# A mixture-of-experts stage with accumulating output additions and three shared sections ahead of the experts, and a feed-forward stage with doubled buffers

**Profile.** How to read it: one execution, slowest core, us unless ns; L and a number is a source line. 1 busy time by engine, 2 the same in 40 slices (tenths; PEclk the granted TensorE clock), 3 DMA queues, 4 the chain that set the end, 5 groups by cost and what they waited for, 6 DMA issues and landing times. The chain is left out here.

```text
span 784.9 us, 15752 instructions
## 1 busy us (share of the span) xinstructions
PE 660.7 (84%) x5534; PEld 550.3 (70%) x5534; DVE 489.1 (62%) x1333; ACT 348.4 (44%) x975; POOL 270.5 (34%) x280
## 2 busy tenths in 40 slices
PE   5698899999999999997688488999847882999975
PEld 5586778788887878775567356666536881888865
DVE  5679775775767575769576468777677331343353
ACT  2456366565646565655033145556411231443320
POOL 3055466343323333333000263443300771000572
PEclk8999999999999999998679579999956995899998
DMA  9110200000000000000176033443110102241154
GB/s 288 48 62 2 75 2 8 0 7 0 0 7 0 7 0 0 0 1 1 60 197 166 15 80 86 96 94 90 36 55 0 35 17 72 79 116 51 47 76 50
DMA packets 52587, 39.72 MB, mean 51 GB/s; under 512 B 4709, under 2 KB 46699, under 8 KB 52542
## 3 DMA queue, kind: packets, MB, share of 16 engines
q1 hardware_dynamic: 47278, 29.65, 13.7%
q0 software_dynamic: 4688, 8.24, 5.6%
q10 hardware_dynamic: 576, 1.25, 0.4%
HBM read 18.63 MB, written 5.77 MB: 31 GB/s over the span
## 5 line engine op out<-in xcount | busy, mean ns | idle before, releaser
L380 POOL TENSOR_TENSOR probs<-probs,rec 128x1024 f32<-128x1024 f32 x64 | 121.3, 1896 | 219.7 <-DVE rec L821 219.7
L466 ACT ACTIVATE probs<-psS,nmx 128x256 f32<-128x256 f32 x256 | 118.2, 482 | 3.1 <-DVE nmx L812 3.1
L2167 DVE TENSOR_TENSOR m_a<-m_s,m_psU 128x256 f32<-128x256 f32 (+1 forms) x96 | 42.2, 442 | 66.7 <-ACT m_s L1980 66.6
L1980 ACT ACTIVATE m_s<-m_psG 128x256 f32<-128x256 f32 (+1 forms) x96 | 38.6, 402 | 94.4 <-PE m_psU L1892 94.4
L812 DVE TENSOR_REDUCE nmx<-psS 128x4 f32<-128x1024 f32 x64 | 77.6, 1214 | 1.1 <-PE psS L602 1.1
L602 PE MATMUL psS<-k,q 64*128 64x256 f32 x512 | 72.9, 404 | 3.4 <-ACT probs L466 3.4
L613 PE MATMUL psT<-ident,probs 128*128 128x128 f32 x512 | 70.2, 282 | 2.9 <-POOL probs L380 2.9
L613 PEld LDWEIGHTS psT<-ident,probs 128*128 128x128 f32 x512 | 60.2, 146 | 4.8 <-POOL probs L380 4.6
L476 ACT COPY probs<-psT 128x512 f32<-128x512 f32 x64 | 37.5, 586 | 58.7 <-PE psT L613 56.0
L629 PE MATMUL psM<-probs,v 128*64 128x128 f32 x512 | 54.9, 291 | 8.4 <-DVE probs L817 6.5
L1884 POOL DMA_INDIRECT k1T<-expert_out,m_slot x32 | 30.7, 958 | 89.5 <-DMA expert_out<-m_eo 80.0
(11 more groups left out here) (272 smaller groups left out, 1684.9 us busy)
## 6 DMA issues: line engine op xcount, KB each, us to landing
s_kc<-k1T SPq DMA_DIRECT2D x16, 256.0 KB
s_k_blocks<-k1T SPq DMA_DIRECT2D x64, 48.0 KB
s_q_blocks<-s_q1T POOLq DMA_DIRECT2D x64, 48.0 KB, 2.2
sgu_raw<-in_L_ffn_rg SPq DMA_DIRECT2D x8, 256.0 KB, 3.5
sgu_raw<-in_L_ffn_ru SPq DMA_DIRECT2D x8, 256.0 KB, 4.3
rd<-in_L_ffn_rd SPq DMA_DIRECT2D x8, 256.0 KB, 4.9
s_k_blocks<-zeros SPq DMA_DIRECT2D x1, 2048.0 KB, 13.2
s_q_blocks<-zeros SPq DMA_DIRECT2D x1, 2048.0 KB, 9.9
```

Of the source, the lines that this page charges most:

```text
L380: pool.tensor_tensor(part, part, rec[:, unit % 2, :].rearrange("p (h k) -> p h k", k=1).to_broadcast([P, 4, 256]), ALU.mult).then_inc(prob ...
L466: last = act.activation(pr[:, slot, r, i, :], psS[:, unit, r, 256 * i:256 * i + 256], ACT.Exp, bias=nmx[:, unit, h:h + 1], accum_out=total ...
L1980: act.activation(s[:, k % 2, 0:n], psG[:, k % 2, 0:n], ACT.Silu).then_inc(s_ready, 1)
L2167: dve.tensor_tensor(dst, s[:, k % 2, 0:n], psU[:, k % 2, 0:n], ALU.mult).then_inc(a_ready, 1)
```

**Old kernel.**

| what | value |
| --- | --- |
| device time, median of 3 runs | 780.92 us (780.27 to 782.05) |
| profiled execution's own time | 786.68 us |
| its span | 784.9 us |
| feed-forward stage, from its first DVE instruction to the end of its last matmul | 387.4 to 433.7 us |
| mixture, first shared-section matmul to the end | 602.4 to 784.9 us |
| TensorE (PE) busy over the span | 660.7 us (84%) |
| VectorE (DVE), ScalarE (ACT), GpSimd (POOL) busy | 489.1, 348.4, 270.5 us |
| the 32 scatters to `gathered` (L1878) | start 610.0 to 650.0 us, 0.98 us each, 1.28 us apart in the later ones, median 2.2 us from issue to landing |
| the load of `xg` behind them | 652.2 us, 7.51 us |
| the 32 gathers to `k1T` (L1884) | 731.0 to 760.0 us, 0.95 us each |
| TensorE busy in the 10 us from 750, and in the 10 from 760 | 6.41 us, 6.60 us |
| a shared tile (one of 16 in a section), start to start | 1.91 us for two |

**Computes.**

```python
def _L0_ffn_ref(x, ...):            # w1, w2 dequantised; F = 512
    h = layernorm(x) * ln_gamma + ln_beta
    y = silu(h @ w1 + fc1_bias)
    return x + 0.5 * (y @ w2 + fc2_bias)

def _L1_ffn_ref(x, router_w, rg, ru, rd, sg, su, sd):   # T = 2048 tokens, E = 8, K = 2
    capacity = max(int(1.25 * T / E), 1)                # 320
    probs = softmax(rms_normalised(x) @ router_w.T)
    topk_p, topk_i = top_k(probs, K)
    rw = topk_p / sum(topk_p)
    # every expert takes its first `capacity` tokens, in order of token number
    gate = silu(xg @ rg); up = xg @ ru                  # 512 wide, per expert
    eout = (gate * up) @ rd
    routed = zeros.at[dispatch].add(eout * w)           # weight of the token at this expert
    shared = silu(x @ sg) * (x @ su) @ sd               # 1024 wide, all tokens
    return shared + routed
```

**Patch.** In the feed-forward stage `hT`, `y`, `psH` and `psZ` get two halves, used by turns, so that the waits on them go one chunk further back; the transposes, the layer norms and the splits of the next chunk stand earlier in each engine's order, and one small Silu stands at the head of ScalarE's list.

In the mixture, three shared sections run ahead of the experts and one behind them. Each expert owns 384 slots (320 used) in `gathered`, and a row has 131 elements: the token's features, its number, its first choice and the gap of its two logits. `xg` lies in `k1T`, is loaded with three DMAs, and is transposed two experts at a time, within the expert rounds. From the extra columns VectorE makes each slot's weight and token number. ScalarE applies the weight when it reads an expert's result out of PSUM, and GpSimd adds that result straight onto the rows of `out` in DRAM with three accumulating indirect DMAs per expert, one expert after another. `out` is written with `m.x` before that (three quarters of it with the shared part in it), and the last section's shared part is added at the end by two accumulating DMAs. `expert_out`, the 32 gathers and the combining on VectorE are gone.

The feed-forward stage:

```diff
-        hT = sb("f_hT", [P, 2, N], F32R)
-        y = sb("f_y", [P, FT, N])
+        hT = sb("f_hT", [P, 2, 2, N], F32R)
+        y = sb("f_y", [P, 2, FT, N])
-        psH = ctx.enter_context(nc.psum_tensor("psH", [P, N], F32))
+        psH = ctx.enter_context(nc.psum_tensor("psH", [P, 2, N], F32))
         psY = ctx.enter_context(nc.psum_tensor("psY", [P, FT, N], F32))
-        psZ = ctx.enter_context(nc.psum_tensor("psZ", [P, N], F32))
...
-                    at_least(pe, h_copied, c)
+                    at_least(pe, h_copied, c - 1)
...
-                        last = pe.transpose(psH[:, t * P:(t + 1) * P], n2[:, t, :], m.ident[:])
+                        last = pe.transpose(psH[:, c % 2, t * P:(t + 1) * P], n2[:, t, :], m.ident[:])
...
-                    at_least(pe, z_read, c)
+                    at_least(pe, z_read, c - 1)
...
                 transpose_in(0)
+                transpose_in(1)
                 up(0)
-                transpose_in(1)
                 up(1)
+                transpose_in(2)
                 for c in range(CHUNKS - 2):
-                    transpose_in(c + 2)
                     down(c)
                     up(c + 2)
+                    if c == 0:
+                        transpose_in(3)
                 down(CHUNKS - 2)
                 down(CHUNKS - 1)
...
-                        at_least(act, z_full, c)
-                        act.activation(y[:, f, :], psY[:, f, :], ACT.Silu,
+                        at_least(act, z_full, c - 1)
+                        act.activation(y[:, c % 2, f, :], psY[:, f, :], ACT.Silu,
+                act.activation(y[:, 0, 0, 0:1], m.cols[:, 0:1], ACT.Silu)
                 scale_h(0)
                 scale_h(1)
-                for c in range(CHUNKS - 2):
+                silu(0)
+                for c in range(1, CHUNKS - 1):
                     silu(c)
-                    scale_h(c + 2)
-                silu(CHUNKS - 2)
+                    scale_h(c + 1)
                 silu(CHUNKS - 1)
...
-                    at_least(dve, y_full, c * FT)
-                    chain.add(dve.tensor_copy(hT[:, 0, :], h[:])).wait()
-                    dve.tensor_tensor(hT[:, 1, :], h[:], hT[:, 0, :].bitcast(F32), ALU.subtract).then_inc(hT_ready, 1)
+                    at_least(dve, y_full, (c - 1) * FT)
+                    chain.add(dve.tensor_copy(hT[:, c % 2, 0, :], h[:])).wait()
+                    dve.tensor_tensor(hT[:, c % 2, 1, :], h[:], hT[:, c % 2, 0, :].bitcast(F32), ALU.subtract).then_inc(hT_ready, 1)
...
                 layer_norms(0)
+                layer_norms(1)
                 split_h(0)
-                layer_norms(1)
+                split_h(1)
                 late.moments(EARLY, B)
                 late.finish()
-                split_h(1)
...
                 layer_norms(3)
+                split_h(3)
                 residual(0)
-                split_h(3)
                 residual(1)
```

The mixture:

```diff
+ROW = P + 3
...
-    m.slots = E * m.capacity
+    m.stride = -(-m.capacity // P) * P
+    m.slots = E * m.stride
...
-    m.gathered = nc.dram_tensor("gathered", (m.slots, D), F32, kind="Internal").ap()
-    m.expert_out = nc.dram_tensor("expert_out", (m.slots + 1, D), F32, kind="Internal").ap()
+    m.gathered = nc.dram_tensor("gathered", (m.slots, ROW), F32, kind="Internal").ap()
...
-        u = sb("m_u", [P, B, D])
+        u = sb("m_u", [P, B, ROW])
         uT = sb("m_uT", [P, 2, B * P], F32R)
-        xgT_hi = sb("m_xgT_hi", [P, SLOTS], F32R)
-        xgT_lo = sb("m_xgT_lo", [P, SLOTS], F32R)
-        xg = sb("m_xg", [P, ST, D])
+        xgT_hi = sb("m_xgT_hi", [P, E * CAP], F32R)
+        xgT_lo = sb("m_xgT_lo", [P, E * CAP], F32R)
+        xg = m.k1T[:].bitcast(F32).rearrange("p g n -> p (g n)")[:, 0:E * ST * ROW].rearrange("p (e t d) -> p e t d", e=E, t=ST)
...
-        SH_ROUNDS = B * P // N // 4
+        SH_ROUNDS = B * P // N // 2
         EX_ROUNDS = E // 2
+        EARLY_ROUNDS = SH_ROUNDS - 1
+        LATE = 4 * EARLY_ROUNDS
...
-        def sections(engine, body, before_experts=None):
-            for i in range(SH_ROUNDS):
+        def sections(engine, body, before_experts):
+            for i in range(EARLY_ROUNDS):
                 body(Section("shared", i))
-            if before_experts:
-                before_experts()
-            body(Section("expert", 0))
-            with engine.Fori(1, EX_ROUNDS - 1) as i:
-                body(Section("expert", i))
-            body(Section("expert", EX_ROUNDS - 1, last=True))
-            for i in range(SH_ROUNDS):
-                body(Section("shared", i, 1, last=i == SH_ROUNDS - 1))
+            before_experts()
+            for i in range(EX_ROUNDS):
+                body(Section("expert", i, last=i == EX_ROUNDS - 1))
+            body(Section("shared", EARLY_ROUNDS, last=True))
...
+                sp.dma_start(out[LATE:B].rearrange("b s d -> s b d"), m.x[:, LATE:B, :]).then_inc(stored, 16)
+                for g in range(EARLY_ROUNDS - 1):
+                    sp.wait_ge(shared_read, 2 * g + 2)
+                    sp.dma_start(out[4 * g:4 * g + 4].rearrange("b s d -> s b d"), m.x[:, 4 * g:4 * g + 4, :]).then_inc(stored, 16)
                 sp.wait_ge(scattered, 16 * 2 * B)
-                sp.dma_start(xg[:], m.gathered.rearrange("(t p) d -> p t d", p=P)).then_inc(xg_loaded, 16)
+                sp.wait_ge(consts, 5)
+                slots = m.gathered.rearrange("(e t p) d -> p e t d", e=E, p=P)
+                for c, (at, rows) in enumerate(SLOT_TILES):
+                    sp.dma_start(xg[0:rows, :, c, :], slots[0:rows, :, c, :]).then_inc(xg_loaded, 16)
+                g = EARLY_ROUNDS - 1
+                sp.wait_ge(shared_read, 2 * g + 2)
+                sp.dma_start(out[4 * g:4 * g + 4].rearrange("b s d -> s b d"), m.x[:, 4 * g:4 * g + 4, :]).then_inc(stored, 16)
...
-                    for b in range(2):
-                        sp.wait_ge(down_read, i * 2 + (SH_ROUNDS * 2 + b + 1))
-                        whole, (at, rows) = len(SLOT_TILES) - 1, SLOT_TILES[-1]
-                        sp.dma_start(m.expert_out[bass.ds((i * 2 + b) * CAP, at)].rearrange("(t p) d -> p t d", p=P),
-                                     eo[:, b, 0:whole, :]).then_inc(eo_stored[b], 16)
-                        sp.dma_start(m.expert_out[bass.ds((i * 2 + b) * CAP + at, rows)],
-                                     eo[0:rows, b, whole, :]).then_inc(eo_stored[b], 16)
...
-                for g in range(4):
-
-                    sp.wait_ge(combined, g + 1)
-                    sp.dma_start(out[4 * g:4 * g + 4].rearrange("b s d -> s b d"), m.x[:, 4 * g:4 * g + 4, :]).then_inc(stored, 16)
                 sp.wait_ge(stored, 64)
+                sp.wait_ge(added, 16 * len(SLOT_TILES) * E)
+                sp.wait_ge(late_added, 32)
...
+                pool.iota(u[:, :, D], pattern=[[P, B]], base=1, channel_multiplier=1, allow_small_or_imprecise_dtypes=True).then_inc(consts, 1)
+                pool.memset(xg[:, :, ST - 1, :], 0.0).then_inc(consts, 1)
+
...
+                pool.wait_ge(weights_ready, 1)
+                pool.wait_ge(stored, 64)
+                for e in range(E):
+                    pool.wait_ge(expert_read, e + 1)
+                    at_least(pool, added, 16 * len(SLOT_TILES) * e)
+                    for c, (at, rows) in enumerate(SLOT_TILES):
+                        pool.indirect_dma_start(out_rows, bass.IndirectOffsetOnAxis(ap=token[0:rows, e, c:c + 1], axis=0),
+                                                eo[0:rows, e % 2, c, :], None, bounds_check=B * P - 1, oob_is_err=False,
+                                                compute_op=ALU.add).then_inc(added, 16)
+
+                pool.wait_ge(added, 16 * len(SLOT_TILES) * E)
                 for b in range(2):
-                    pool.wait_ge(eo_stored[b], 32 * EX_ROUNDS)
-                for t in range(B):
-                    for c in range(TOP):
-                        pool.indirect_dma_start(picked[:, c, t, :], None, m.expert_out,
-                                                bass.IndirectOffsetOnAxis(ap=slot[:, c, t:t + 1], axis=0)).then_inc(picked_in[t // 4], 16)
+                    pool.wait_ge(late_ready, b + 1)
+                    t = LATE + 2 * b
+                    pool.dma_start(out[t:t + 2].rearrange("b s d -> s b d"), late_part[:, 2 * b:2 * b + 2, :], accum_op=ALU.add).then_inc(late_added, 16)
...
+                            pe.wait_ge(x_done, sec.item0 + (X_XGT + b + 1))
+                        if sec.kind == "expert" and b == 1 and not sec.last:
+                            transpose_pair(sec.i + 1)
...
+                        if sec.kind == "expert":
+                            if isinstance(sec.i, int) and sec.i == 0:
+                                pe.wait_ge(shared_read, EARLY_ROUNDS * 2 + (b - 1))
+                            else:
+                                pe.wait_ge(expert_read, sec.i * 2 + (b - 1))
+                        elif sec.last:
```

(134 more changed lines are left out.)

42 lines of the change are left out of this document (21 added, 21 removed).

**Outcome.** The edit saved 3.3% of the run time.

| | before | after |
| --- | --- | --- |
| device time, median | 780.68 us (780.27 to 782.05, 4 runs) | 754.62 us (750.52 to 756.16, 4 runs) |
| ratio after / before, 95% interval | | 0.9668 [0.9619, 0.9717] |
| span of the profiled execution | 784.9 us | 748.8 us |
| feed-forward stage, first DVE instruction to the first of the second attention | 387.45 to 436.94: 49.5 us | 383.87 to 422.61: 38.7 us |
| first row-normalising of the mixture to the first scatter | 573.5 to 610.0: 36.5 us | 559.9 to 597.2: 37.3 us |

The change takes 26.1 us off the median.

The account below looks back on a forecast made before the run. TensorE was taken to set the mixture's end, together with two stalls for rows going through DRAM. Gains of 24 us there and 5 us in the feed-forward stage sum to 29: 780.9 becomes 752 us, between 743 and 764.

Parts of the forecast that it names:

- What held up the last section: End of the mixture: the last product ended at 779.4 us before, held up by gathers that landed only at 764.9.
- The third section hides the load: Mixture, ahead of the experts: a third shared section of 22.2 us fills TensorE's 13.79 us wait for the expert rows.
- Transposes and experts: Mixture: expert products start at 670.7 us, four rounds of 59.6 plus about 3 us of transposes, ending near 733.
- The tail stays about 5 us: Behind the last product: still about 5 us, with a copy and an accumulating DMA in place of a store.
- The sum for the mixture, 24 us: Whole mixture: 24 us gained, with one section of 22.2 us behind the experts ending at 755.5 us, 779.4 before.
- The feed-forward stage, 5 us: Feed-forward stage: doubled buffers and early Silu return most of TensorE's 2.96 and 2.67 us waits, about 5 us.
- The way to the other side: Experts' accumulating DMAs: hidden up to about 9 us per expert; at 12.5 us the kernel takes 784 us; slower 0.04.

**Why the prediction was right, and which of its terms were off.**

The forecast was 752 us, 24 us from the mixture and 5 us from the feed-forward stage; the kernel took 754.62 us where it had taken 780.68. The sum is better than its terms. Timed alone, the mixture gave 19.4 us, some 5 less than forecast, and the feed-forward stage 10.1 us, 5 more: the two misses cancel, and that is luck.

**The main cause.** In the kernel before, TensorE lost time at two places of the mixture. It stood still for 13.8 us ahead of the experts, waiting for the load of the scattered rows. And its last shared section took 30.5 us where the one before it took 21.9. The change puts a shared section into the first gap. It takes the 32 gathers and the combining of their rows out, by adding each expert's result onto the output while the next experts run, and the last section then takes 22.2 us. In the traces the pieces are 19.9 us from the filled gap (21.4 us between the last section ahead and the first expert product became 1.5), 3.5 us lost to the transposes that now lie within the expert rounds and to waits there, 8.3 us from the last section, and 1.5 us lost in the tail: 23.2 us, where 23.3 were measured from the first scatter to the end.

Neither does it alone. With three sections ahead and the gathers kept, the kernel took 785.6 us where the one before took 782.7: 32 gathers, 39 us, still followed the last expert, and only one section, 22 us, was left to hide them. With the accumulating DMAs and two sections ahead it took 779.6 us, since the 13.6 us gap stayed. With both, and the old feed-forward stage, it took 763.4 us: 19.4 us of gain from two steps of which one brings nothing alone and the other 3 us. The prediction did not say that the two need each other; it had summed them on one timeline, which comes to the same.

**What held up the last section: the right place, for a reason that was wrong in part.** The prediction said that the section was held up by gathers that landed only at 764.9 us. That was the third group of four; the 32 gathers start between 731.0 and 770.2 us, and not up to 760.0 as the table of the time before has it. VectorE waited for them only once. TensorE was also held up by the combinings themselves, which stand in VectorE's order between the products that TensorE needs. From the timelines of the kernel before:

```profile
751.31 2.31 DVE L2124 SCALAR_TENSOR_TENSOR x<-k1T,m_weight,x 128x128 f32<-128x128 f32 x8
754.01 0.38 PE L1890 MATMUL m_psG<-m_uT,sgu 128*128 128x256 f32 x1 [1.58 <-DVE m_a L2167]
...
756.49 2.31 DVE L2124 SCALAR_TENSOR_TENSOR x<-k1T,m_weight,x 128x128 f32<-128x128 f32 x8
759.18 0.39 PE L1890 MATMUL m_psG<-m_uT,sgu 128*128 128x256 f32 x1 [1.58 <-DVE m_a L2167]
...
764.93 2.33 DVE L2124 SCALAR_TENSOR_TENSOR x<-k1T,m_weight,x 128x128 f32<-128x128 f32 x8 [1.28 <-DMA k1T<-expert_out,m_slot]
767.64 0.58 PE L1890 MATMUL m_psG<-m_uT,sgu 128*128 128x256 f32 x1 [2.96 <-DVE m_a L2167]
```

Two of the three stops have no wait for rows behind them, and 1.28 us of the third is such a wait. After the third the matmuls ran at a lower granted clock (0.79 from 770 to 779 us), and the last 64 took 8.79 us where they take 7.30 otherwise. The forecast of the gain does not depend on this, since the combining goes with the gathers. No kernel takes out one and keeps the other.

**The third section hides the load: right.** It was priced at 22.2 us and took 21.9, and TensorE's wait of 13.79 us is gone.

**Transposes and experts: right.** From the end of the third section to the end of the last one, 87.3 us were forecast for the first transposes, the expert rounds with the other transposes, and the last section; 655.0 to 741.8 us, 86.8 us, was measured.

**The tail stays about 5 us: missed by 2 us.** From TensorE's last product to the end it was 5.5 us before and 7.0 after. A copy, 1.2 us on GpSimd and an accumulating DMA of 3.4 us to its landing stand where one combining on VectorE, 2.31 us, and one store, 2.3 us to its landing, stood.

**The sum for the mixture, 24 us:** the traces say 23.3 us from the first scatter to the end with both parts changed, and 20.6 with the mixture alone; the timed comparison of the mixture alone says 19.4 us. The lower figures are explained in part: in the trace of the mixture alone one expert's adds took 10.6 us, and TensorE waited 1.68 and 1.65 us behind ScalarE's wait for the adds, where the same two waits were 0.78 and 1.28 us in the changed kernel. The rest stays open.

**The feed-forward stage, 5 us: the term that was most mis-sized.** It gave 10.1 us in the timed comparison of this part alone, and some 10.7 us of stage length in every trace (49.0 to 49.8 us in four with the old form, 38.7 to 38.9 in four with the new). The prediction counted two waits for ScalarE, 2.96 and 2.67 us, and nothing else. In their place the windows show two terms. Idle time of TensorE fell by 7.0 us (15.2 to 8.2), since the smaller waits for the split halves and for the buffers went as well. And 3.9 us came from matmuls that did not change: the clock. Their busy time goes with the form of the stage: 34.4 and 34.6 us in two traces with the old one, 30.6 and 29.9 in two with the new. Granted clock in 5 us stretches, the kernel before (columns as in all windows, the clock behind the POOL column):

```profile
390.00:395.00 5.00, 2.94 (x9) 2.22 (x8) 3.76 (x14) 0.78 (x1) 0.00 (x0) 0.66 1.03 336
395.00:400.00 5.00, 3.62 (x11) 2.54 (x10) 3.33 (x22) 1.32 (x2) 0.00 (x0) 0.66 1.19 301
400.00:405.00 5.00, 3.42 (x9) 2.66 (x10) 3.98 (x18) 3.17 (x5) 0.00 (x0) 0.68 0.61 148
405.00:410.00 5.00, 5.00 (x41) 4.77 (x39) 2.23 (x10) 0.78 (x1) 0.00 (x0) 0.98 0.42 104
```

and the kernel after:

```profile
390.00:395.00 5.00, 5.00 (x16) 3.86 (x16) 4.45 (x24) 2.86 (x5) 0.00 (x0) 0.65 1.14 314
395.00:400.00 5.00, 4.42 (x31) 3.74 (x30) 4.55 (x21) 3.43 (x5) 0.00 (x0) 1.00 0.95 229
```

Matmuls of 512 columns start 0.43 us apart at 1.2 GHz and 0.23 at 2.4 GHz. Before, they went over to the short step only near 405 us, 18 us into the stage, and TensorE had stopped for 2.06 us ahead of them and for 2.96 us among them. After, they did near 393.5 us, 10 us in, and TensorE had run through from 389.08. At the other end the wait of 2.67 us was followed by 32 small matmuls in 5.44 us, where after the change 64 take 7.30. The Trainium skill, "TensorE: Matmul & The Clock Gate", "Part 1: The HAM clock gate", says that the array runs at 1.2 GHz unless recent activity has released it to 2.4; these rows agree.

**The way to the other side: the right mechanism, priced near, in part by luck, and not taken.** The prediction said that up to about 9 us per expert the adds would stay hidden behind the last section, and that 12.5 us would bring the kernel to 784 us. They took 7.1 to 9.2 us. When every add was made to wait for the one before, they took 12.2 us per expert in the mean, and the kernel 782.5 us. From the first expert product to the end that was 120.7 us, where the prediction's own times give 117.3. The 784 us, though, had no gain of the feed-forward stage taken off, and that helps the agreement. What the prediction left out is that the adds reach TensorE earlier than at the end: there are two result buffers, so ScalarE waits for an earlier expert's adds, and TensorE behind it. With the slow adds TensorE stood 12.1, 5.0 and 6.4 us in this way, and even at 7.1 to 9.2 us per expert 0.78 and 1.28 us, which fell to 0.17 each when every expert had its own result buffer. The Trainium skill, "DMA: Bandwidth & Descriptors", "Rules for kernel authors", says why the experts' adds cannot simply overlap: an accumulate reads its destination and writes it later, and another write that lands in between is lost. No run here tried that.

**What the chain of waits says of this, and what it does not.** After the change it runs through the adds from 672 to 720 us. Given a result buffer for every expert, so that nothing waits for them but the end, the kernel's trace was only 1.7 us shorter from the first expert product to the end. The chain names what came last at each step; a second path, TensorE's own work, was nearly as long.

**What to carry to other kernels.**

Where two stalls lie on one timeline, one ahead of a stage and one behind it, price both ends together: work moved into the first gap is work taken from the cover of the second, and here that alone gave nothing until the tail behind the last expert was made short. A series of DMAs that go one after another is hidden as long as its period is about that of the work above it, so compare the two (7.1 to 9.2 us of adds under 7.7 us of TensorE per expert cost about 2 us, 12.2 us cost the whole gain), and test it with a kernel in which the period is longer. And in a stage with many short waits count all of TensorE's idle time, and the matmuls that run at half clock because of it, not only the two longest waits.

**What the runs showed of the hardware.**

- An accumulating indirect DMA of 128 rows of 512 bytes from SBUF to DRAM kept GpSimd for 1.56 us, one of 64 rows for 1.44. The 24 of them, every third of 64 rows, landed 3.2 us after their issue in the median (2.5 to 5.7); the scatter without accumulation (rows of 524 bytes in the same kernel) kept it for 0.98 us, and its landing took 2.2 us in the kernel before. Three in a row and the landing of the last came to 7.1 to 9.2 us in the changed kernel, and to as much as 10.6 us with the old feed-forward stage ahead; the same three with a wait after each came to 11.2 to 15.0 us.
- Switching ScalarE from Silu to Exp and back ahead of the first expert cost two table loads of 1.28 us each, 656.46 to 659.31 us with the Exp between, and TensorE 1.83 us of waiting. The Trainium skill, "ScalarE: Activation LUTs", "What ACT_TABLE_LOAD costs", gives about 2.66 us for a switch, 1.28 of it the load itself; the load agrees, and no drain of 1.38 us is seen between these instructions, so a switch took 1.3 us here and not 2.66.
